# Softmax attention: one 128-column matmul for a head's values and sums, all of k before all of v, rotation tables from one pass

### What is the reference?

```python
q = apply_rope((layernorm(x) @ Wq.T + bq).reshape(B, S, 16, 64).transpose(0, 2, 1, 3), cos, sin)
k = apply_rope(...)           # the same with Wk, bk
v = (layernorm(x) @ Wv.T + bv).reshape(B, S, 16, 64).transpose(0, 2, 1, 3)
scores = softmax(einsum('bhqd,bhkd->bhqk', q, k) / 32, axis=-1)
out = einsum('bhqk,bhkd->bhqd', scores, v)
x = x + out.transpose(0, 2, 1, 3).reshape(B, S, 1024) @ Wo.T
```

### Which lines change?

- v_sb holds 192 columns for each pair of heads: v of one head, 64 ones, v of the other. One matmul of 128 columns gives a head's values and sums; each head has a bank of its own. Two copies across partitions bring the sums to the values' partitions.
- Each bank is released by itself, and the first values of a head pair are issued one step later, together with the second.
- k of all four groups is made first, then v of all. The next group's tiles are made between k chunks.
- v_sb lies over w_k, which is written to HBM and read again for the second sequence. The bias of v shares its place with pv_s and is loaded for each sequence.
- The rotation tables are computed for four blocks of 512 positions at once, 32 frequencies each on 128 partitions, and spread by eight matmuls; this follows the statistics of the first four tiles.

```diff
-    w_k, w_v, w_q, w_o = (sb(nm, [128, NCH, D], BF16) for nm in ("a_wk", "a_wv", "a_wq", "a_wo"))
+    w_v, w_q, w_o = (sb(nm, [128, NCH, D], BF16) for nm in ("a_wv", "a_wq", "a_wo"))
-    v_sb = sb("v_sb", [128, NT, D], BF16)
+    v_at = place[0]
+    w_k = sb("a_wk", [128, NCH, D], BF16)
+    place[0] = v_at
+    v_sb = sb("v_sb", [128, NT, NCH, 192], BF16)
...
 # GpSimd, pool_attn_a
             for g_ in range(NG):
                 for c in range(NCH):
+                    if g_ + 1 < NG and c % 2 == 1:
+                        pool_rstd(g, n, k0 + (g_ + 1) * 4 + c // 2)
                     pool_cos(g, "kev", (s, "k", g_, c), c, g_)
-                if g_ + 1 < NG:
-                    for tl in range(4):
-                        pool_rstd(g, n, k0 + (g_ + 1) * 4 + tl)
...
+            g.memset(v_sb[:, 0:6, :, 64:128], 1.0).then_inc(sm["ones"], N("ones", s))
...
 # SyncE, sp_attn_a, behind the second pass of loads
+            if s == 0:
+                sy.wait_ge(sm["wks"], V("wks", n))
+                sy.wait_ge(sm["pv"], V("pv", (s, NG * NCH * NT - 1)))
+                for hf in range(2):
+                    sy.dma_start(w_k[:, hf * 4:hf * 4 + 4, :], wks[:, hf * 4:hf * 4 + 4, :]
+                                 ).then_inc(sm[f"wr{hf}"], N(f"wr{hf}", n, 16))
...
 # TensorE, pe_attn_a
+                if g_ + 1 < NG and c >= 4:
+                    pe_a_flip(t, n, s, (g_ + 1) * 4 + c - 4)
+        for i in range(NG * 8):
+            g_, tl, hf = i // 8, i // 2 % 4, i % 2
...
         def values(i):
             qg, hp, kc = place_of(i)
-            if kc == 0 and i > 0:
-                t.wait_ge(sm["nev"], V("nev", (s, i // 16 - 1)))
-            fl = dict(start=(kc == 0), stop=(kc == NT - 1), skip_group_check=True)
             for hh in range(2):
-                r = slice(hh * 64, hh * 64 + 64)
-                h0 = (2 * hp + hh) * 64
-                t.matmul(half[4][r, :], v_sb[:, kc, h0:h0 + 64], e_sb[:, i % 4, hh * 512:(hh + 1) * 512],
-                         tile_position=(0, hh * 64), **fl)
-            for hh in range(2):
-                r = slice(hh * 64, hh * 64 + 64)
-                ins = t.matmul(half[5][r, :], ones_b[:], e_sb[:, i % 4, hh * 512:(hh + 1) * 512],
-                               tile_position=(0, hh * 64), **fl)
+                if kc == 0 and i > 0:
+                    t.wait_ge(sm["nev"], V("nev", (s, i // 16 - 1, hh)))
+                ins = t.matmul(half[4 + hh], v_sb[:, kc, hp, hh * 64:hh * 64 + 128], e_sb[:, i % 4, hh * 512:(hh + 1) * 512],
+                               start=(kc == 0), stop=(kc == NT - 1))
             ins.then_inc(sm["pv"], N("pv", (s, i)))
...
             if i + 2 < n_st:
                 scores(i + 2)
+            if i % 16 == 2:
+                values(i - 2)
             between(i)
-            if i > 0:
+            if i > 0 and i % 16 != 1:
                 values(i - 1)
...
 # VectorE, dve_attn_a
+        if s == 0:
+            dve_tables(v)
...
             for c in range(NCH):
+                if g_ + 1 < NG and c % 2 == 0:
+                    dve_stats(v, n, k0 + (g_ + 1) * 4 + c // 2, a_xt, 2)
...
-            v.tensor_copy(pv_s[:], half[5])
-            v.tensor_copy(pv_u[:], half[4]).then_inc(sm["nev"], N("nev", (s, i)))
+            for hh in range(2):
+                v.tensor_copy(pv_x[:, hh, :], half[4 + hh]).then_inc(sm["nev"], N("nev", (s, i, hh)))
...
+            v.tensor_copy(pv_s[0:64, :], pv_x[64:128, 0, :])
+            v.tensor_copy(pv_s[64:128, :], pv_x[0:64, 1, :]).then_inc(sm["nrm"], N("nrm"))
...
 # ScalarE, act_attn_a
             for c in range(NCH):
+                if g_ + 1 < NG and c in (2, 4, 6, 7):
+                    tt = (g_ + 1) * 4 + (c // 2 - 1 if c < 7 else 3)
+                    if tt > (g_ + 1) * 4:
+                        flip_out(tt - 1)
+                    tile(tt)
                 chunk("k", g_, c, bk_c)
             if g_ + 1 < NG:
-                for tl in range(4):
-                    tile((g_ + 1) * 4 + tl)
-                    flip_out((g_ + 1) * 4 + tl)
+                flip_out((g_ + 1) * 4 + 3)
```

More of the change, by code:

```diff
@@ L52 @@
     "rope",
+    "ones",
+    "wks", "wr0", "wr1",
     "vmm",
@@ L131, in emit @@
     xs = nc.dram_tensor("xs", [NSEQ, S, D], F32, kind="Internal")
+    wks = nc.dram_tensor("wks", [128, NCH, D], BF16, kind="Internal")
     dr = {}
@@ L159, in emit @@
     psw = sb("psw", [128, 128], BF16)
-    ones_b = sb("ones_b", [128, 64], BF16)
     one1 = sb("one1", [128, 1])
@@ L179, in emit @@
     e_sb = sb("e_sb", [128, 4, 1024], BF16)
-    pv_u = sb("pv_u", [128, 512])
+    pv_x = sb("pv_x", [128, 2, 512])
+    bv_bc = sb("bv_bc", [128, D], BF16)
+    place[0] -= 2 * KB
     pv_s = sb("pv_s", [128, 512])
@@ L186, in emit @@
     a_xn = sb("a_xn", [128, 1, D], BF16)
-    bv_bc = sb("bv_bc", [128, D], BF16)
     bq_c = sb("bq_c", [128, NCH])
     bk_c = sb("bk_c", [128, NCH])
-    place[0] = area + 64 * KB
+    place[0] = area + 48 * KB
     pos = sb("t_pos", [128, 512])
@@ L198, in emit @@
     tcb = sb("t_cb", [128, 512])
+    tcs = sb("t_cs", [128, 2, 512], BF16)
+    sels = sb("t_sels", [128, NG, 128], BF16)
     frow = sb("t_frow", [1, 128])
     fcol = sb("t_fcol", [128, 1])
+    poff = sb("t_poff", [128, 1])
     place[0] = area
@@ L287, in pool_init @@
         g.memset(mask2[:], 1.0).then_inc(sm["const"], N("const"))
+        g.memset(sels[:], 0.0).then_inc(sm["const"], N("const"))
         g.wait_ge(sm["const"], last("const"))
@@ L298, in pool_init @@
                         fill=0.0, base=63, pattern=[[0, 1]], channel_multiplier=-1)
-        g.memset(ones_b[:], 1.0)
+        for b in range(NG):
+            s4 = sels[:, b, :].rearrange("p (h i two) -> p h i two", h=2, two=2)
+            g.affine_select(out=s4, in_=s4, compare_op=ALU.not_equal, fill=1.0, base=-32 * b,
+                            pattern=[[0, 2], [-1, 32], [0, 2]], channel_multiplier=1)
+        g.memset(v_sb[:, 6:, :, 64:128], 1.0)
         g.memset(one1[:], 1.0)
@@ L305, in pool_init @@
                allow_small_or_imprecise_dtypes=True)
-        g.iota(grid[:], pattern=[[128, NFC]], base=0, channel_multiplier=1,
+        ins = g.iota(grid[:], pattern=[[128, NFC]], base=0, channel_multiplier=1,
                allow_small_or_imprecise_dtypes=True)
-        f3 = frow[:].rearrange("p (h i two) -> p h i two", h=2, two=2)
+        ins.then_inc(sm["const"], N("const"))
+        for b in range(NG):
+            g.wait_ge(sm["const"], last("const"))
+            g.memset(poff[32 * b:32 * b + 32, :], float(512 * b)).then_inc(sm["const"], N("const"))
+        g.wait_ge(sm["const"], last("const"))
+        f3 = frow[:].rearrange("p (b i) -> p b i", b=NG)
         for i in range(32):
-            ins = g.memset(f3[:, :, i, :], float(np.float32(10000.0 ** (-i / 32.0))))
+            ins = g.memset(f3[:, :, i], float(np.float32(10000.0 ** (-i / 32.0))))
         ins.then_inc(sm["const"], N("const", "all"))
@@ L331, in pool_attn_a @@
         load_w(g, n, "wv", w_v, dr["aWvT"])
-        g.dma_start(bv_bc[:], dr["abv"][0:1, :].partition_broadcast(128)).then_inc(sm["bv"], N("bv", n, 16))
         load_w(g, n, "wq", w_q, dr["aWqT"])
@@ L336, in pool_attn_a @@
             k0 = s * 2 * NT
+            if s > 0:
+                g.wait_ge(sm["nrm"], V("nrm", (s - 1, NG * NCH - 1)))
+            g.dma_start(bv_bc[:], dr["abv"][0:1, :].partition_broadcast(128)).then_inc(sm["bv"], N("bv", (n, s), 16))
             for tt in range(4):
@@ L340, in pool_attn_a @@
                 for c in range(NCH):
+                    if g_ + 1 < NG and c % 2 == 1:
+                        pool_rstd(g, n, k0 + (g_ + 1) * 4 + c // 2)
                     pool_cos(g, "kev", (s, "k", g_, c), c, g_)
-                if g_ + 1 < NG:
-                    for tl in range(4):
-                        pool_rstd(g, n, k0 + (g_ + 1) * 4 + tl)
+            g.wait_ge(sm["pmm"], V("pmm", (s, "k", NG - 1, NCH - 1)))
+            if s == 0:
+                g.wait_ge(sm["wks"], V("wks", n))
+            g.memset(v_sb[:, 0:6, :, 64:128], 1.0).then_inc(sm["ones"], N("ones", s))
             for c in range(NCH):
@@ L485, in sp_attn_a @@
                 load_x(sy, n, k, a_xt, 2, s, t)
+                if s == 0 and t == 8:
+                    for hf in range(2):
+                        sy.wait_ge(sm[f"wk{hf}"], V(f"wk{hf}", n))
+                    sy.dma_start(wks[:], w_k[:]).then_inc(sm["wks"], N("wks", n, 16))
             for t in range(NT):
@@ L582, in pe_swap, with pe_tables @@
                  ).then_inc(sm["pmm"], N("pmm", key))
+    def pe_tables(t):
+        t.wait_ge(sm["tab"], V("tab", "cos"))
+        t.wait_ge(sm["sin"], V("sin", "sin"))
+        for i in range(2 * NG):
+            if i > 1:
+                t.wait_ge(sm["sin"], V("sin", i - 2))
+            t.matmul(half[4 + i % 2], sels[:, i // 2, :], tcs[:, i % 2, :], start=True, stop=True
+                     ).then_inc(sm["frq"], N("frq", i))
     def pe_attn_a(t, n, s):
```

(89 more changed lines are left out.)

### What does the profiler show before the change?

One profiled execution on the slowest core, in us unless ns is written; L12 is line 12 of the kernel. 1 busy time (PEld: TensorE's weight loads), 2 busy tenths in 40 slices (PEclk: granted clock), 3 DMA queues, 4 the chain that ended last, 5 costly groups with the idle time before them and its releaser, 6 DMA issues.

```text
span 3724.7 us, 51871 instructions; the slowest of 8 cores (3689.0 to 3724.7 us)
## 1 busy us (share of the span) xinstructions
PE 3240.1 (87%) x18066; PEld 1307.5 (35%) x18066; DVE 1369.6 (37%) x2003; ACT 1773.9 (48%) x2009; POOL 706.3 (19%) x822
## 2 busy tenths in 40 slices
PE   2889999996889999996399989959999964999899
PEld 1332222222332222222144434425545532444344
DVE  5544333333553333332212312226666641222122
ACT  2348877884338887884132223214544531323231
POOL 2320000000330000000421232122232225112311
PEclk9899999998999999998599989979999986999999
DMA  7100000002100000012841241071111128322311
GB/s 127 46 23 1 12 24 23 35 23 91 46 23 1 7 29 23 24 35 72 152 94 47 90 91 46 25 153 66 58 58 69 52 77 136 77 66 74 88 46 46
DMA packets 74331, 211.84 MB, mean 57 GB/s; under 512 B 12064, under 2 KB 14176, under 8 KB 74080
## 3 DMA queue, kind: packets, MB, share of 16 engines
q1 hardware_dynamic: 49296, 153.68, 12.4%
q0 software_dynamic: 24784, 54.85, 9.3%
HBM read 196.17 MB, written 67.11 MB: 71 GB/s over the span
## 4 chain that ended last, share of the span: by engine, by line
PE 74%; DVE 10%; DMA 6%; issue 5%; POOL 2%; ACT 2%; SPq 0%; DVEq 0%; another core or an unknown queue 0%; ACTq 0%; POOLq 0%
PE wide L747 12%; PE wide L736 10%; PE bank L637 9%; PE wide L625 8%; PE bank L641 6%; PE wide L778 6%; PE bank L762 6%; PE bank L647 4%; PE bank L866 3%; PE bank L656 3%; PE wide L570 2%; DMA w2s<-fW,idxw 2%; PE bank L545 2%; PE bank L601 2%; DMA a_xt<-xin 1%
## 5 line engine op out<-in xcount | busy, mean ns | idle before, releaser
L1194 ACT ACTIVATE e_sb<-wide 128x1024 bf16<-128x1024 f32 x1024 | 1023.7, 1028 | 209.9 <-PE wide L625 206.6
L736 PE MATMUL wide<-f_xnT,w1s 128*128 128x512 bf16 x2048 | 459.6, 386 | 76.6 <-DMA w1s<-fW,idxw 48.5
L747 PE MATMUL wide<-h_sb,w2s 128*128 128x512 bf16 x2048 | 464.1, 384 | 24.0 <-DMA w2s<-fW,idxw 11.7
L637 PE MATMUL bank<-e_sb,v_sb 128*64 128x512 bf16 x2048 | 416.7, 403 | 65.9 <-DVE pv_u L955 65.9
L1218 ACT ACTIVATE h_sb<-wide,b1f 128x512 bf16<-128x512 f32 x256 | 175.9, 688 | 551.5 <-PE wide L736 443.5
L625 PE MATMUL wide<-ring,k_sb 64*128 64x512 bf16 x2048 | 400.9, 388 | 8.0 <-DVE ring L927 4.7
L641 PE MATMUL bank<-e_sb,ones_b 128*64 128x512 bf16 x2048 | 393.8, 380 | 0.0
L357 POOL TENSOR_TENSOR rt<-raw,cos_t 128x512 bf16<-128x512 bf16 x128 | 148.2, 1158 | 1033.3 <-DVE raw L987 878.4
L736 PEld LDWEIGHTS wide<-f_xnT,w1s 128*128 128x128 bf16 x2048 | 202.5, 99 | 331.0 <-issue 97.4
L1034 DVE COPY f_xnT<-bank 128x1024 bf16<-128x1024 bf16 x64 | 44.0, 691 | 686.2 <-PE bank L545 686.2
L747 PEld LDWEIGHTS wide<-h_sb,w2s 128*128 128x128 bf16 x2048 | 199.8, 98 | 267.2 <-issue 41.3
(11 more groups left out here) (168 smaller groups left out, 3698.4 us busy)
## 6 DMA issues: line engine op xcount, KB each, us to landing
a_xt<-xin SPq DMA_DIRECT2D x64, 512.0 KB, 4.0
f_xt<-xs SPq DMA_DIRECT2D x64, 512.0 KB, 4.2
xs<-a_xt SPq DMA_DIRECT2D x32, 512.0 KB, 2.6
xs<-f_xt SPq DMA_DIRECT2D x32, 512.0 KB, 4.3
b_xt<-xs SPq DMA_DIRECT2D x32, 512.0 KB, 3.3
xs<-b_xt SPq DMA_DIRECT2D x32, 512.0 KB, 2.6
yout<-f_xt SPq DMA_DIRECT2D x32, 512.0 KB, 4.4
wof<-fWo POOLq DMA_DIRECT2D x4, 1024.0 KB, 19.2
```

The costliest lines, as they stand in the source:

```text
L637: t.matmul(half[4][r, :], v_sb[:, kc, h0:h0 + 64], e_sb[:, i % 4, hh * 512:(hh + 1) * 512], tile_position=(0, hh * 64), **fl)
L736: ins = t.matmul(half[fc % 2], w1s[s][:, c, fc * 128:(fc + 1) * 128], xT[:, c, :], start=(c == 0), stop=(c == NCH - 1))
L747: ins = t.matmul(half[2 + jc % 2], w2s[:, fc, jc * 128:(jc + 1) * 128], h_sb[:, fc, :], start=(fc == 0), stop=(fc == NFC - 1))
L1194: a.activation(e_sb[:, i % 4, :], wide[i % 2][:].rearrange("p a b -> p (a b)"), AF.Exp, scale=INV_SCALE_A).then_inc(sm["ex"], N("ex", (s, i)))
```

### How long did it take before?

| | |
|---|---|
| time, median of 3 | 3729.58 us (3726.56 to 3732.14) |
| profiled execution, its time | 3726.25 us |
| profiled execution, span of the slowest core | 3724.7 us |
| PE busy in the span | 3240.1 us (87%) |
| ACT busy in the span | 1773.9 us (48%) |
| DVE busy in the span | 1369.6 us (37%) |
| 0 to 60 us: DMA share | 1.00, 155 GB/s |
| 0 to 60 us: DVE busy, PE busy | 35.82 us, 2.11 us |
| 400 to 900 us: PE busy, ACT busy | 463.61 us, 388.61 us |

### Faster or slower?

Run time went down by 3.8%.

The changed kernel took 3590.98 us (median of 4 runs, 3585.93 to 3692.73) against 3729.47 us before: a ratio of 0.9624, 95% interval 0.9605 to 0.9643, or 138.5 us less.

What follows compares the result with a forecast made beforehand. The prediction took TensorE to set each 1.20 us attention step, with ScalarE's exponential at 1.028 us. Its terms, 85 + 62 - 8 + 50 + 20 = 209 us, gave 3,520 us, range 3,450 to 3,600.

Steps and rivals of the forecast that it cites:

- The rival: Attention steps, follow-up's rival: the number of matmuls a step counts, so added matmuls give 3,740 to 3,780 us; no chance stated.
- The steps: Attention, 768 steps with a q or output matmul: one change of tile shape goes, about 0.11 us each, 85 us.
- full-width matmuls would save no time of their own: Attention: two full 128-column matmuls cost about what two half-width pairs cost; nothing expected from fewer matmuls.
- just above ScalarE: Attention: a step falls from 1.20 to 1.07 to 1.09 us, against the exponential's 1.028 us on ScalarE.
- The ends of head pairs: Attention, 64 head-pair ends: releasing single banks and delaying first values hides nearly all of TensorE's 65.9 us wait, 62 us.
- The term for tiles during k: Before attention: next tiles made during k and unbroken v win back about half the boundary part of TensorE's wait, 50 us.
- the loads keep the rest: Group boundaries before attention: the load of two slots keeps the rest of TensorE's wait for normalized tiles; no separate size.
- The start: Kernel start: tables no longer precede first statistics; about 25 of 35 us of VectorE work leaves, but DMA is full: 20 us.
- the longer normalizations and the reloads: Two longer normalizations at head-pair ends, plus w_k's reload and the bias reload, give back some 8 us.

### Why the direction was right and the time in the range, and two terms were not

**Main cause, shown.** The kernel became 138.5 us faster mostly because TensorE changes the shape of its tiles once less in each attention step that also has a q or output matmul. Such a matmul uses the whole array; values and sums before used it in halves of 64 columns, and now use it whole. The start of the values moved from 0.32 us behind that matmul to 0.22 us, and the step went from 1.20 to 1.08 us: where shapes differ, the weights are loaded only as the matmul starts, and where they agree, under the matmul ahead (0.21 us early). That the unhidden load, of 0.09 to 0.11 us, is the whole price was not tried by itself. With values and sums put back into pairs of 64 columns, and all else as changed, the kernel took 3685.4 us and attention was 94.4 us longer, of the 128.1 us that the change had gained there. The rival, that half as many matmuls cost less, fell: in the kernel before, the q and output matmuls alone split into pairs of 64 columns, which adds 896 matmuls, made attention 72.0 us shorter (ratio of the times 0.9852, interval 0.9759 to 0.9946).

The Trainium skill, "TensorEngine Tiling (Array Packing)", Key Properties, says that a change of tiling mode drains TensorE while a change of tile within a mode does not. The traces agree that the change costs time: neighbours of different shapes start 0.32 us apart, those of one shape 0.21 to 0.24. The drain itself stands in no row.

**The steps were sized rightly.** The prediction put 85 us on them, 0.11 us in the 768 steps that have a q or output matmul; undoing the shape alone cost 94.4 us. That full-width matmuls would save no time of their own also held: 0.53 us to the next scores for the two whole ones, 0.55 for the four halves. The prediction saw a step of 1.08 us as just above ScalarE, by an exponential's length of 1.028 us; where they follow closely, exponentials start 0.93 us apart, so ScalarE had more room than that.

**The ends of head pairs were put too high.** TensorE waited 65.9 us for the copies that empty the old banks when a head pair ends. The prediction had nearly all of it hidden, 62 us, by the release of each bank by itself and by issuing the first values one step later. Holding them back was worth 26.3 us in attention: without it the kernel took 3608.8 us. Of the 128.1 us, the shape and this leave 7.4 us for the rest, the release of each bank and what the longer normalization takes back, if the parts add. So the ends gave 33.7 us. The starts of the exponentials say nearly the same: the 62 intervals at the ends fell by 38.6 us together, 5.8 of which are the 0.09 us that the other intervals lost on average, so 32.8. TensorE's wait did fall, to 10.1 us. The step that failed was to count TensorE's wait as time gained: values held back keep a tile of exponentials, of which there are four, and ScalarE now waits 0.58 us at each end for it, 37.4 us in all; the matmul that sets the tile free still waits for the second copy (0.22 us at the end that was looked at).

**The term for tiles during k was wrong.** The prediction expected 50 us from making the next group's tiles between the chunks of k, and v without a break. From the first k matmul to the first exponential, the first sequence took 182.5 us before (75.09 to 257.6) and 181.7 after; the second 181.6 (927.99 to 1109.6) and 175.1 (853.50 to 1028.64). That is 7.3 us in all. They were more than lost at the second sequence's start, where the first k matmul came 63.8 us after the last exponential and not 55.5 (60.5 to 63.9 on the eight cores, 53.6 to 56.4 before); the trace has the reload of w_k there beside the store and the load of x, and a store, on the chain of work that ended last, that took 12.05 us against 5.65 before. That this reload is the reason was not tried.

The failing step was to take TensorE's wait for tiles as a matter of overlap. v ran unbroken, as forecast, in 56.2 us, but a group of k that prepares tiles took 28.4 to 30.0 us where its matmuls need 17.1. Nor did the loads keep the rest, as the prediction said: with only an eighth of each tile loaded, the groups still started 28.7 and 28.2 us apart. What the changed kernel's trace suggests instead is that the engines pass the delay around, each by the order that the program gives its work. The timeline of one such chain, for the third tile of a group (start us, length us, engine, line, operation):

```profile
101.60 1.24 ACT L1198 ACTIVATE a_xn<-a_xt,rn 128x1024 bf16<-128x1024 f32 x1
101.97 1.28 DVE L953 BATCH_NORM_STATS2 st<-a_xt 128x6 f32<-128x512 f32 x2
102.74 1.25 ACT L1222 ACTIVATE raw<-wide,bk_c 128x512 bf16<-128x512 f32 x2
103.62 1.15 POOL L383 TENSOR_TENSOR rt<-raw,cos_t 128x512 bf16<-128x512 bf16 x1 [2.10 <-DVE mv L956]
104.87 0.22 POOL L337 TENSOR_SCALAR rn<-mv 128x1 f32<-128x1 f32 x1
106.40 1.24 ACT L1198 ACTIVATE a_xn<-a_xt,rn 128x1024 bf16<-128x1024 f32 x1 [0.79 <-POOL rn L341]
```

The tile's statistics begin at 101.97 us without a wait for its load. GpSimd takes them up only at 104.87, behind the rotation of a k chunk, and that rotation needs the chunk's copy by ScalarE, begun at 102.74 behind the normalization of the tile ahead (the row names VectorE's statistics, which end at nearly the same moment). The group's normalizations follow each other 4.8 to 5.8 us apart in this way, and each chunk of k behind them waits too. That this order is the cause is read from the trace and was not tried; the run with an eighth of each tile excludes only the loads.

TensorE also runs slower after such waits. Two stretches of the changed kernel (us; busy us of PE, PEld, DVE, ACT and POOL, the granted clock, the DMA's share and GB/s):

```profile
80.00:86.50 6.50, 3.35 (x16) 1.33 (x15) 2.34 (x5) 3.33 (x4) 2.40 (x5) 0.76 0.91 277
86.50:92.50 6.00, 5.98 (x15) 2.19 (x16) 1.70 (x2) 0.69 (x1) 1.15 (x1) 0.51 0.92 258
```

Busy for 3.35 of 6.5 us in the first, it had a granted clock of 0.51, the 1.2 GHz level, in the second; eight matmuls of k took 3.57 us there and take 1.89 at 2.4 GHz. The kernel before pays this too: its first 16 matmuls of a group of k took 5.20 to 5.72 us (granted clock 0.66 in the second group, 0.61 in the third), where the 16 of q, without a wait ahead of them, took 3.62 at 1.00.

**The start was right.** 20 us were forecast because the rotation tables no longer precede the first tiles' statistics. The first k matmul came 18.6 us earlier (75.09 to 56.51) and the first exponential 19.4 (257.6 to 238.2): the tables hold VectorE for 11 us (40.2 to 51.2), behind the first four tiles' statistics, in place of 46 us (5.1 to 51.2) ahead of them.

**The sum.** 209 us were forecast and 138.5 measured, 9 us inside the upper end of the range from 3,450 to 3,600. By the traces, term by term: the steps gave 94.4 us for 85, the ends 33.7 for 62, the tiles during k 7.3 for 50, and the start 18.6 for 20. For the longer normalizations and the reloads 8 us had been set aside; the two places where a sequence ends lost 8.3 and 3.0 us. The three layers behind attention, whose code is unchanged, took 5.7 us more on the traced core, which says little: they differ by 30 us from core to core of one execution. The range held the time because the largest term, the steps, was right; the two that were wrong were both too large.

### What carries over to other kernels?

Put TensorE work of one tile shape next to each other: with short matmuls, a change of shape cost 0.10 us here beside a 512-column matmul's 0.22 us, and splitting a full matmul into two halves can pay when its neighbours are halves. When a wait of TensorE is hidden, look at which buffer the postponed work keeps, for the engine one step away can inherit the wait, as ScalarE did here with 0.58 us at each end. An instruction's length is not its pace: the exponentials are 1.03 us long and start 0.93 us apart. And before counting the wait at a group boundary as overlap to be won, follow one tile through every engine's order of work that it passes: here, work moved into the loop over k went at that loop's pace.

### What was not expected of the hardware?

Two 64-column matmuls side by side took 0.24 us where one of 128 columns took 0.22, so the halves cost next to nothing beside the 0.10 us of a change of shape; a kernel with 896 more matmuls was faster by 72.0 us of attention. Across a change of shape the weight load started with its matmul, and between neighbours of one shape 0.21 us ahead of it. With an eighth of the bytes of the next tiles loaded, the second and third groups of k took 28.7 and 28.2 us in place of 28.8 and 28.4.
